# Building adjacency blocks with one product per window, two groups to a bank, and turning block sums later in the step

## The edit

A group of three windows is built by three products instead of five. The first window's product covers all 245 columns of the group: its keys are 98 columns of one-hots followed by 147 columns that are zero in all rows but the last, which holds the base constant. So it sets the base for the whole group, and the other two products (147 and 98 columns) accumulate on it; before, each window opened its own new columns and added to those it shared with the window before it. Two groups (30 nodes, 490 columns) now fill one PSUM bank, called a unit, and ScalarE copies a unit at a time. The ring of window one-hots has six groups instead of four, and that of gathered one-hots three batches instead of four. The first four steps build ten groups instead of nine. The self-loop pieces follow the unit borders.

In both aggregations the turns of the finished dense block and of a finished gathered block stand together behind 43 products instead of behind 12 and behind 20. ScalarE's copies out of the turned bank come one step later in its order; its scaling of the dense sum comes after the first copies of built groups, and the one of the gathered sum right behind it. VectorE scales both at spot 10 of 14, before at 6 and 8. `tmp_d` is one buffer for each aggregation.

```diff
+UNIT = 2
+UPB = -(-GPB // UNIT)
+UNITS = 3
+KEY_AT = (0, KEYS, KEYS + 3 * NT)
+KEY_COLS = KEYS + 5 * NT
-SPOTS = (0, 1, 3, 4, 6, 7, 9, 10, 12)
-AHEAD = len(SPOTS)
+SPOTS = (0, 1, 3, 4, 6, 7, 9, 10, 12, 13)
+AHEAD = GPB
+EXTRA = 4
-OHR = 4
+OHR = 6
-GOR = 4
+GOR = 3
@@ prepare, at the start
-        dve.memset(m.agg.oh_k[96:P, :, :, NT:], BASEONE)
-        dve.memset(m.agg.oh_k[96:P, :, 0, 0:NT], BASEONE)
-        dve.memset(m.agg.oh_k[96:P, :, 1:, 0:NT], 0.0)
+        dve.memset(m.agg.oh_k[96:P, :, 0:KEYS], BASEONE)
+        dve.memset(m.agg.oh_k[96:P, :, KEYS:], 0.0).then_inc(s_under, 1)
+        dve.wait_ge(s_under, 1)
+        dve.memset(m.agg.oh_k[0:P - 1, :, 2 * NT:KEYS], 0.0)
@@ groups_of
-    return range(min(GPB + AHEAD * step, GPB * NADJ), min(GPB + AHEAD * (step + 1), GPB * NADJ))
-PIECES = ((0, 30, 1), (30, 75, 4), (75, 105, 6), (105, P, GPB - 1))
+    start = lambda k: min(GPB + AHEAD * k + min(k, EXTRA), GPB * NADJ)
+    return range(start(step), start(step + 1))
+PIECES = ((0, 30, 0), (30, 60, 1), (60, 90, 2), (90, P, UPB - 1))
@@ one_hots
-        last = dve.tensor_scalar(a.oh_k[some, n % OHR, i % ROLES, 0:c1 - c0], m.iota_k[some, c0:c1], m.keyrem[some, 0, j, w:w + 1],
+        at = KEY_AT[i % ROLES]
+        last = dve.tensor_scalar(a.oh_k[some, n % OHR, at:at + c1 - c0], m.iota_k[some, c0:c1], m.keyrem[some, 0, j, w:w + 1],
@@ build_group
+def unit_of(n):
+    q, g = divmod(n, GPB)
+    return UPB * q + g // UNIT, g % UNIT == 0, g % UNIT == UNIT - 1 or g == GPB - 1
-    if n >= 3:
-        pe.wait_ge(a.s_adj, n - 2)
-    bank, made = m.ps[:, n % 3, :], 0
+    if opens and unit >= UNITS:
+        pe.wait_ge(a.s_adj, unit - UNITS + 1)
     for i in windows_of(g):
-        rows, keys, (c0, c1) = a.oh_r[:, n % OHR, i % ROLES, :], a.oh_k[:, n % OHR, i % ROLES, :], span(i)
-        if made > c0:
-            pe.matmul(bank[:, c0:made], rows, keys[:, 0:made - c0], start=False, stop=True)
-        last = pe.matmul(bank[:, made:c1], rows, keys[:, made - c0:c1 - c0], start=True, stop=i == windows_of(g)[-1])
-        made = c1
+        at, (c0, c1) = KEY_AT[i % ROLES], span(i) if i % ROLES else (0, KEYS)
+        col = g % UNIT * KEYS
+        last = pe.matmul(m.ps[:, unit % UNITS, col + c0:col + c1], a.oh_r[:, n % OHR, i % ROLES, :], a.oh_k[:, n % OHR, at:at + c1 - c0],
+                         start=opens and i == windows_of(g)[0], stop=closes and i == windows_of(g)[-1])
@@ keep_built: one copy for each unit
+    unit, _, closes = unit_of(n)
+    if not closes:
+        return
-    counts = m.ps[:, n % 3, 0:KEYS].bitcast(U8).rearrange("r (g c k) -> r g k c", c=NT, k=4)
+    counts = m.ps[:, unit % UNITS, 0:UNIT * KEYS].bitcast(U8).rearrange("r (g c k) -> r g k c", c=NT, k=4)
@@ loops_after
-    if g == 0 and q > 1:
-        self_loops(dve, m, q - 1, 2)
-    if g == 2 and q > 1:
-        self_loops(dve, m, q - 1, 3)
-    if g in (4, 7):
-        self_loops(dve, m, q, (4, 7).index(g))
+    if g in (1, 3) and q > 1:
+        self_loops(dve, m, q - 1, 2 + (1, 3).index(g))
+    if g in (5, 7):
+        self_loops(dve, m, q, (5, 7).index(g))
@@ v_main
-                if g == 6 and 0 <= k - 2 < nd:
+                if g == 10 and 0 <= k - 2 < nd:
                     v_dense_out(dve, k - 2)
-                if g == 8:
                     for q in finished(k - 2):
                         v_gather_out(dve, q)
@@ turns
-    def turn_dense(pe, b):
+    def turn(pe, b):
         pe.wait_ge(a.s_dev, blk0 + b + 1)
         done = gb0 + sum(len(finished(i)) for i in range(b))
         if done:
             pe.wait_ge(a.s_gout, done)
         if blk0 + b >= 1:
             pe.wait_ge(a.s_dout, blk0 + b)
         for h in range(KC):
-            last = pe.transpose(m.ps[:, 7, h * P:(h + 1) * P], m.tmp_d[:, b % 2, h * P:(h + 1) * P], m.id32[:, :])
+            last = pe.transpose(m.ps[:, 7, h * P:(h + 1) * P], tmp_d[:, b % 2, h * P:(h + 1) * P], m.id32[:, :])
+        for g in finished(b):
+            pe.wait_ge(a.s_gev, gb0 + g + 1)
+            for h in range(KC):
+                last = pe.transpose(m.ps[:, 7, C + h * P:C + (h + 1) * P], m.tmp_g[:, g % 2, h * P:(h + 1) * P], m.id32[:, :])
         last.then_inc(a.s_dtp, 1)
-
-    def turn_gather(pe, g, i):
-        pe.wait_ge(a.s_gev, gb0 + g + 1)
-        pe.wait_ge(a.s_dout, blk0 + i)
-        for h in range(KC):
-            last = pe.transpose(m.ps[:, 7, C + h * P:C + (h + 1) * P], m.tmp_g[:, g % 2, h * P:(h + 1) * P], m.id32[:, :])
-        last.then_inc(a.s_gtp, 1)
@@ t_main
-                if c == 12 and i >= 1:
-                    turn_dense(pe, i - 1)
-                if c == 20:
-                    for g in finished(i - 1):
-                        turn_gather(pe, g, i)
+                if c == 43 and i >= 1:
+                    turn(pe, i - 1)
@@ a_main
-        for k in range(nd + 2):
+        for k in range(nd + 3):
             groups = groups_of(k - 1) if not second else ()
             for g in range(STEPS):
-                if g == 0 and 0 <= k - 2 < nd:
+                for n in at_spot(groups, g):
+                    keep_built(act, m, n)
+                if g == 1 and 0 <= k - 2 < nd:
                     a_dense_lo(act, k - 2)
-                if g == 2:
                     for q in finished(k - 2):
                         a_gather_lo(act, q)
-                for n in at_spot(groups, g):
-                    keep_built(act, m, n)
-                if g == 4 and 0 <= k - 2 < nd:
-                    a_out(act, p.dense[k - 2], 0, a.s_dtp, blk0 + k - 1, a.s_dout)
-                if g == 7:
-                    for q in finished(k - 2):
-                        a_out(act, q, C, a.s_gtp, gb0 + q + 1, a.s_gout)
+                if g == 4 and 0 <= k - 3 < nd:
+                    a_out(act, p.dense[k - 3], 0, a.s_dtp, blk0 + k - 2, a.s_dout)
+                    for q in finished(k - 3):
+                        a_out(act, q, C, a.s_dtp, blk0 + k - 2, a.s_gout)
```

More of the change, by code:

```diff
@@ L61 @@
 GR = 6
-GOR = 4
+RING_AT = 5792
+GOR = 3
 XT = 16
@@ L289, in prepare @@
     assert take.next <= m.r2
-    take = Place(m, m.work)
+    take = Place(m, m.work - KI * NSB * 24)
     nodes, nodeh = take("nodes", [P, NT], F32), take("nodeh", [P, NT], F32)
@@ L308, in prepare @@
     shift, gain = take("t1_shift", [P, NT], F32), take("t1_gain", [P, NT], F32)
-    assert take.next <= m.work + 8192
+    assert take.next <= m.work + RING_AT
     S = m.short_sem
-    s_xd = S("a_xd")
+    s_xd, s_under = S("a_xd"), S("a_under")
     s_pad, s_dst, s_src, s_words, s_rows, s_kept = (S("a_" + n) for n in ("pad", "dst", "src", "words", "rows", "kept"))
@@ L788 @@
 assert all(groups_of(i).stop <= GPB * (PLACE[i] + 3) for i in range(DENSE[0]))
+assert all(len(groups_of(i)) <= len(SPOTS) for i in range(DENSE[0]))
 def window(w):
@@ L805, in aggregate_tensors @@
     take = Place(m, m.work)
-    m.oh_g, m.tmp_d = take("oh_g", [P, GOR, BT, P], F16), take("tmp_d", [P, 2, C], F32)
+    m.oh_g, tmp_d2 = take("oh_g", [P, GOR, BT, P], F16), take("tmp_d2", [P, 2, C], F32)
     x_at = take.next
-    a.oh_r, a.oh_k = take("oh_r", [P, OHR, ROLES, P], F16), take("oh_k", [P, OHR, ROLES, 3 * NT], F16)
+    m.tmp_d = (m.at("tmp_d1", m.work - KI * NSB * 24, [P, 2, C], F32), tmp_d2)
+    take = Place(m, m.work + RING_AT)
+    a.oh_r, a.oh_k = take("oh_r", [P, OHR, ROLES, P], F16), take("oh_k", [P, OHR, KEY_COLS], F16)
     take = Place(m, m.r5 + PARTR * 2048)
@@ L817, in aggregate_tensors @@
     a.first, a.sel, a.pick = take("x_first", [P, NT], F32), take("x_sel", [P, NT], F32), take("x_pick", [P, NT], F32)
-    a.tmp = m.tmp_d
     assert take.next <= m.r5 + PACK * WJ * WP * 4
@@ L832, in aggregate_tensors @@
     a.s_goh, a.s_gused = S("agg_goh"), S("agg_gused")
-    a.s_ghi, a.s_gev, a.s_gtp, a.s_gout = S("agg_ghi"), S("agg_gev"), S("agg_gtp"), S("agg_gout")
+    a.s_ghi, a.s_gev, a.s_gout = S("agg_ghi"), S("agg_gev"), S("agg_gout")
     a.x_chain, a.x_at, a.x_idx, a.x_gat = S("agg_x_chain"), S("agg_x_at"), S("agg_x_idx"), S("agg_x_gat")
@@ L977, in one_hots @@
         dve.tensor_scalar(a.oh_r[some, n % OHR, i % ROLES, :], m.iota_r[some, :], m.keyrem[some, 1, j, w:w + 1], None, ALU.is_equal)
-        last = dve.tensor_scalar(a.oh_k[some, n % OHR, i % ROLES, 0:c1 - c0], m.iota_k[some, c0:c1], m.keyrem[some, 0, j, w:w + 1],
+        at = KEY_AT[i % ROLES]
+        last = dve.tensor_scalar(a.oh_k[some, n % OHR, at:at + c1 - c0], m.iota_k[some, c0:c1], m.keyrem[some, 0, j, w:w + 1],
                                  m.keyrem[some, 2, j, w:w + 1], ALU.is_equal, ALU.mult)
     last.then_inc(a.s_oh, 1)
+def unit_of(n):
+    q, g = divmod(n, GPB)
+    return UPB * q + g // UNIT, g % UNIT == 0, g % UNIT == UNIT - 1 or g == GPB - 1
 def build_group(pe, m, n):
     a, g = m.agg, n % GPB
+    unit, opens, closes = unit_of(n)
     pe.wait_ge(a.s_oh, n + 1)
-    if n >= 3:
-        pe.wait_ge(a.s_adj, n - 2)
-    bank, made = m.ps[:, n % 3, :], 0
+    if opens and unit >= UNITS:
+        pe.wait_ge(a.s_adj, unit - UNITS + 1)
```

(45 more changed lines are left out.)

## The program it belongs to

```python
def _gcn_conv(x, W, row, col, n_nodes):
    xl = x @ W.T
    ones = jnp.ones(row.shape[0], dtype=x.dtype)
    deg = jax.ops.segment_sum(ones, col, num_segments=n_nodes)
    dis = jnp.where(deg > 0, deg ** (-0.5), 0.0).astype(x.dtype)
    norm = dis[row] * dis[col]
    msg = xl[row] * norm[:, None]
    return jax.ops.segment_sum(msg, col, num_segments=n_nodes)

# with self loops, on the layer-normed x
h = _gcn_conv(x, W1, row, col, n_nodes)          # 256 -> 512
h = jax.nn.relu(_batchnorm(h, g1, b1))
h = _gcn_conv(h, W2, row, col, n_nodes)          # 512 -> 256
h = _batchnorm(h, g2, b2)
return jax.nn.relu(h + res)
# then: gelu(x @ W1 + b1), the best of 8 experts by a softmax gate, x + that expert's output times its probability
```

## Baseline

| | |
|---|---|
| time, median of 3 runs | 1639.76 us (1639.61 to 1640.67) |
| span of the profiled execution | 1907.0 us |
| TensorE matmul busy | 1557.8 us (82%), 10941 instructions |
| VectorE busy | 1104.1 us (58%) |
| ScalarE busy | 824.5 us (43%) |
| GpSimd busy | 984.3 us (52%) |
| mean granted TensorE clock | 0.920 |

### One profiled run, no edit

One profiled execution on the slowest core, in us unless ns is written; L12 is line 12 of the kernel. 1 busy time (PEld: TensorE's weight loads), 2 busy tenths in 40 slices (PEclk: granted clock), 3 DMA queues, 4 the chain that ended last, 5 costly groups with the idle time before them and its releaser, 6 DMA issues. The chain is left out here.

```text
span 1907.0 us, 34432 instructions
## 1 busy us (share of the span) xinstructions
PE 1557.8 (82%) x10941; PEld 1058.3 (55%) x10942; DVE 1104.1 (58%) x3885; ACT 824.5 (43%) x1557; POOL 984.3 (52%) x1085
## 2 busy tenths in 40 slices
PE   7344989878988899897588888888977998958998
PEld 7322545444544459795255545454555665536776
DVE  8664767756766666673022333333247676767775
ACT  5432434333433345573123332222138776745665
POOL 2433566656666600155566666666312455555776
PEclk9566999989999999899699999899989999978999
DMA  9253455545555530046577888788558733349993
GB/s 330 54 196 104 162 161 182 164 156 163 174 170 160 164 111 11 0 163 203 166 243 251 287 284 292 265 281 268 181 157 282 267 140 140 138 179 240 276 282 88
DMA packets 206713, 359.14 MB, mean 188 GB/s; under 512 B 30484, under 2 KB 132959, under 8 KB 206312
## 3 DMA queue, kind: packets, MB, share of 16 engines
q1 hardware_dynamic: 154072, 223.72, 35.8%
q0 software_dynamic: 44432, 126.17, 21.1%
q10 hardware_dynamic: 8064, 7.46, 1.8%
HBM read 228.46 MB, written 129.72 MB: 188 GB/s over the span
## 5 line engine op out<-in xcount | busy, mean ns | idle before, releaser
L1335 POOL DMA_INDIRECT grows<-table_dram,gsrc x663 | 643.4, 971 | 432.1 <-issue 188.6
L1267 PE MATMUL ps<-table,adj 128*128 128x512 f16 x2891 | 747.2, 397 | 47.4 <-issue 42.6
L1267 PEld LDWEIGHTS ps<-table,adj 128*128 128x128 f16 x2891 | 392.0, 144 | 257.2 <-issue 95.3
L977 DVE TENSOR_SCALAR oh_r<-iota_r,keyrem 127x128 f16<-127x128 f16 x780 | 206.5, 268 | 135.6 <-PE ps L994 68.5
L1010 ACT ACTIVATE adj<-ps 128x735 f16<-128x735 uint8 (+1 forms) x270 | 190.1, 749 | 205.7 <-PE ps L994 133.4
L978 DVE TENSOR_SCALAR oh_k<-iota_k,keyrem 127x98 f16<-127x98 f16 (+1 forms) x780 | 251.1, 325 | 0.0
L1088 DVE SCALAR_TENSOR_TENSOR tmp_d<-ps,roots,tmp_d 128x256 f32<-128x256 f32 x30 | 14.5, 484 | 294.5 <-ACT tmp_d L1294 201.9
L1216 PE MATMUL ps<-grows,oh_g 128*128 128x512 f16 x663 | 165.1, 384 | 0.9 <-DMA grows<-table_dram,gsrc 0.9
L994 PE MATMUL ps<-oh_k,oh_r 128*128 128x98 f16 x780 | 91.3, 203 | 85.9 <-issue 33.5
L2557 PE MATMUL ps<-wd,h_hi 128*128 x896 | 152.0, 275 | 10.7 <-DVE h_lo L2604 10.7
L994 PEld LDWEIGHTS ps<-oh_k,oh_r 128*128 128x128 f16 x780 | 71.9, 101 | 124.4 <-issue 75.9
(11 more groups left out here) (419 smaller groups left out, 2985.5 us busy)
## 6 DMA issues: line engine op xcount, KB each, us to landing
kept<-sorted_h SPq DMA_DIRECT2D x224, 128.0 KB
adj_dram<-adj SPq DMA_DIRECT2D x60, 367.5 KB
adj<-adj_dram SPq DMA_DIRECT2D x56, 367.5 KB
adj_dram<-adj SPq DMA_DIRECT2D x30, 551.2 KB
cv_raw<-fwd SPq DMA_DIRECT2D x64, 256.0 KB
adj<-adj_dram SPq DMA_DIRECT2D x28, 551.2 KB
table_dram<-table SPq DMA_DIRECT2D x13, 896.0 KB, 4.1
grows<-table_dram,gsrc POOLq DMA_INDIRECT x663
```

The lines of the kernel that those rows point to most:

```text
L977: dve.tensor_scalar(a.oh_r[some, n % OHR, i % ROLES, :], m.iota_r[some, :], m.keyrem[some, 1, j, w:w + 1], None, ALU.is_equal)
L1267: last = pe.matmul(acc, adj[:, :, c], table[:, c, :], start=c == 0, stop=c == NT - 1)
L1335: pool.indirect_dma_start(m.grows[:, n % GR, j, :], None, m.table_dram, bass.IndirectOffsetOnAxis(ap=m.gsrc[:, g, part * BT + j:part * BT ...
```

## Timing with the edit

Run time went up by 1.6%.

The changed kernel took 1665.47 us, the median of four runs (1663.67 to 1670.35), against 1639.72 us for the kernel before in the same session. The ratio is 1.016, with a 95% interval from 1.0143 to 1.0177: some 26 us slower, where about 16 us faster was forecast. The time lies above the predicted range.

What follows compares the result with a forecast made beforehand. The prediction took TensorE to set the pace in both aggregations. Wider products at +10 us and removed waits at -26 us summed to about -16 us, giving 1624 us, range 1602 to 1643 us.

Steps and rivals of the forecast that it cites:

- TensorE sets the pace in both aggregations: Both aggregations: TensorE, busy 87 and 88% of the profiled stretches, runs in order, so its waits set the end.
- The term for what the change removes: TensorE's waits at dense turns (56.7 us), gathered turns (17.0) and part of 33.5 before builds; a quarter of 107, -26 us.
- the gap of 267 us: Whole kernel: the profiled execution was 267 us longer than the timed one, so its waits were not all counted.
- Its bound on all idle time: Whole kernel: TensorE's busy 1557.8 us leave only 82 us idle in 1639.76 us, much of it at stage borders.
- The term for the wider products: Group builds: three wide products take about 0.215 us, 0.035 us more than five; +10 us over 270 groups.
- The counter-case that the prediction named: Turns and builds: waits mostly the profiler's, only the wider products' cost remains, 1648 us; chance of slower overall 0.14.
- a risk in a faster TensorE waiting for adjacency loads: Second aggregation: DMA engines are busy 85%, so a faster TensorE may wait for adjacency loads instead; no size given.

## Afterwards

### Why the prediction was wrong

The outcome has two causes, and the first is the main one. With the late turns alone (turns behind 43 products, ScalarE's copies a step later) the kernel took 1657.35 us against 1640.84 us before, 16.5 us more; with the build part alone (three wide products, two groups to a bank, other rings) it took 1653.49 us, 12.7 us more. Together they took 1665.47 us, where 1624 us was forecast.

**The late turns were given a gain and no cost, and they cost most.** The prediction said that TensorE sets the pace in both aggregations, and asked of the turns only which of TensorE's waits they would end. In the second aggregation the pace is that of GpSimd's gather loads. GpSimd issues 323 indirect loads there, each 0.95 us with 0.30 us behind it, 404 us of the 412.5 us that the stage took before. In nine traces, from the unchanged kernel (the second trace) to the full change, the stage is 96 to 99 us longer than the summed time of these issues, and 323 times 0.30 us is 97 us.

The late turns made issues longer. Moving ScalarE's copies a step later let its conversions of weights and inputs start earlier, so that VectorE's subtractions for them (two SBUF operands) ran directly behind its one-hots and no longer after idle time. Most issues that start in such a stretch wait for its end: single issues took up to 3.27 us, the 323 issues took 333.31 us instead of 315.41 us, and the stage 431.1 us. With the build part alone the issues took 314.57 us and the stage 412.9 us. Two runs show that the order of VectorE's work is the cause. The kernel before with no turn moved, but with VectorE's subtractions delayed to stand right behind one-hots, took 1657.53 us, a loss as large; its issues took 331.58 us. The late turns with one-hots between the conversions took 1646.76 us, with no issue over 1.48 us. In the full changed kernel the same spreading brought 1665.47 down to 1657.97 us.

The Trainium skill, SBUF — State Buffer, "Who interferes with whom" and the table in "Summary: rules for kernel authors", says that a VectorE instruction with two SBUF inputs contends with a GpSimd instruction that reads SBUF, and that the second one to issue blocks until the first finishes. Behind idle time the traces agree, with holds of up to 0.5 us. Behind other VectorE work the hold was up to six instructions long (2.3 us), and there the measurement decides. The indices of these loads lie in SBUF; that reading them is what is held fits, but no run separates it.

**The term for what the change removes, 26 us, was 0.3 us.** The prediction took a quarter of 107 us of waits at turns and builds as real. They came from an execution of 1907.0 us, where timed runs take 1640 us. In a second trace of the same kernel, with a span of 1639.5 us, these waits are 2.2 and 1.1 us at the turns and 3.3 us at the builds, 6.6 us together, and TensorE is busy 400.00 us of 400 in the first aggregation. In the changed kernel they are 6.3 us. The prediction noted the gap of 267 us, but then scaled the waits by a guess. Its bound on all idle time, 82 us, didn't hold either: it came from TensorE's busy time of 1557.8 us in the long execution, which is 1487.7 us in the second trace, so busy times were no surer than waits. The idle time in it is some 152 us, and the waits that were priced are 6.6 us of it; a wait of 18.9 us for VectorE's one-hots before five of the builds is 18.6 us in the changed kernel. What made that one execution long is open; the mean granted clock was 0.920 in it and 0.957 in the second.

**The term for the wider products, 10 us, came out in size.** With these products alone in the kernel before, the time rose by 9.1 us (to 1650.04 us; 8.5 us by the ratio), and the last dense block of the first aggregation was scaled 8.7 us later. The working was off in a part that cancelled, which is luck: 490 columns took 0.22 us where 343 in five products took 0.17 us, so a group costs 0.05 us more and not 0.035 us, 13 us over 270 groups, and the stage grew by less. Where the other 4 us went is not shown. The counter-case that the prediction named, waits that are mostly the profiler's and only the products remaining, with 1648 us, was right about the waits and close to what the products did; it too gave the late turns no cost.

**TensorE's pace.** In the first aggregation TensorE does set it, busy 400.00 of 400 us, which is why wider products cost time there. In the second one it is busy 94 of 100 us and waits for gathered rows: 16.4 us before, 28.4 us with the late turns alone, 23.4 us in the changed kernel. The prediction saw a risk in a faster TensorE waiting for adjacency loads; no run shows such a wait.

**What stays open.** With the conversions set apart, the late turns still cost 5.8 us by the medians; 3.3 us of them are in the second aggregation of the trace, of which the issues took 2.0 us. 4 to 5 us of the build part lie outside the products; whether the two-group banks or the rings take them wasn't tried. Some issues in a stretch behind other VectorE work (12 of 46 in the two runs with most of them) were let through before its end, without a reason shown. The two parts together cost 26 us and apart 29 us.

### What to carry to other kernels

Before a wait or a busy time in a profile is priced, compare the span with the timed runs: when the profiled execution is a sixth longer, take a second trace. An engine whose only work is to issue loads can pace a stage at 77% busy, when the rest is the 0.30 us behind each issue; whatever moves other engines' work about is then judged by what it does to those issues. Where the bottleneck is full, columns that fewer and wider instructions carry without need cost their time: 147 more columns in two fewer products cost 0.05 us.

### What was not expected of the hardware

VectorE's subtractions with two SBUF operands (six of them 0.40 us apart) held a GpSimd indirect load's issue for 0.0 to 0.5 us when they began after idle time. When they began directly behind other VectorE work they held it for up to 2.3 us, in 34 of 46 cases until the last of them. Where two or fewer stood in a row between one-hots, as placed by the two spreading runs, the longest issue was 1.49 us; in the run with the late turns alone one issue beside two subtractions took 1.64 us. In the first aggregation, where VectorE was busy 352 of 400 us, mostly with one-hots, which have one SBUF tile as input and a column of scalars, the issues kept their pace: 312 took 299.25 us, 0.96 us each.
